# One list of beats for slots, half tiles and solve steps, with scattered slot sums and a wide product for U

**Profile.** One profiled execution on the slowest core, in us unless ns is written; L12 is line 12 of the kernel. 1 busy time (PEld: TensorE's weight loads), 2 busy tenths in 40 slices (PEclk: granted clock), 3 DMA queues, 4 the chain that ended last, 5 costly groups with the idle time before them and its releaser, 6 DMA issues.

```text
span 530.1 us, 13627 instructions
## 1 busy us (share of the span) xinstructions
PE 427.3 (81%) x3799; PEld 337.3 (64%) x3800; DVE 382.5 (72%) x880; ACT 258.3 (49%) x663; POOL 251.7 (47%) x290
## 2 busy tenths in 40 slices
PE   0383375895108999979999899989999999999994
PEld 0383132562105989969897699887777777777772
DVE  0968885799604556786577866567888888888886
ACT  2342079000003666736675366676656566565652
POOL 5054087778775222422215231235656565656561
PEclk9999878755557999989999899999999999999998
DMA  6960011113111555525545255541111111111111
GB/s 112 362 273 1 0 40 45 45 46 119 50 50 58 171 161 168 165 79 159 175 155 175 64 177 164 163 144 37 35 40 35 40 37 38 41 34 42 32 44 27
DMA packets 48618, 50.36 MB, mean 95 GB/s; under 512 B 8528, under 2 KB 36048, under 8 KB 48208
## 3 DMA queue, kind: packets, MB, share of 16 engines
q1 hardware_dynamic: 44496, 41.64, 25.5%
q0 software_dynamic: 4096, 8.40, 5.1%
HBM read 34.02 MB, written 15.99 MB: 94 GB/s over the span
## 4 chain that ended last, share of the span: by engine, by line
PE 63%; POOL 15%; DVE 10%; issue 5%; ACT 3%; DMA 2%; SPq 1%; DVEq 0%; ACTq 0%; POOLq 0%
POOL slot_x L403 14%; PE ps L1004 11%; PE ps L1034 11%; PE ps L1055 8%; PE ps L988 7%; PE ps L1067 6%; PE ps L1081 6%; PE ps L1102 4%; PE ps L1087 3%; PE ps L1048 2%; DMA xs<-x 2%; PE ps L1000 2%; DVE tmp L797 1%; PE ps L1062 1%; ACT xn L475 1%
## 5 line engine op out<-in xcount | busy, mean ns | idle before, releaser
L791 DVE TENSOR_TENSOR tmp<-ps,GY 128x1920 f32<-128x1920 f32 (+14 forms) x60 | 73.5, 1225 | 78.5 <-PE ps L988 74.2
L415 POOL TENSOR_TENSOR KP<-KT 128x960 f32 (+29 forms) x45 | 57.9, 1290 | 132.5 <-PE ps L988 132.3
L988 PE MATMUL ps<-KP,headsum 128*128 128x512 f32 (+7 forms) x176 | 77.6, 559 | 44.1 <-POOL KP L415 23.4
L403 POOL DMA_INDIRECT slot_x<-xn,pos x64 | 74.8, 1169 | 38.3 <-issue 19.2
L1004 PE MATMUL ps<-xn,ksq 128*128 128x128 f32 x584 | 78.6, 279 | 0.0
L1034 PE MATMUL ps<-pj_sb,xn 128*128 x576 | 77.6, 278 | 0.0
L988 PEld LDWEIGHTS ps<-KP,headsum 128*128 128x128 f32 x176 | 33.1, 220 | 68.3 <-POOL KP L415 27.2
L1004 PEld LDWEIGHTS ps<-xn,ksq 128*128 128x128 f32 x584 | 72.5, 196 | 4.5 <-issue 3.1
L797 DVE SCALAR_TENSOR_TENSOR tmp<-tmp,powr 128x1792 f32<-128x1792 f32 (+13 forms) x56 | 73.9, 1319 | 1.6
L431 POOL DMA_INDIRECT gy<-slot_y,ix x64 | 62.7, 980 | 19.3 <-issue 10.1
L516 ACT COPY xn<-ps 128x128 f32<-128x128 f32 x74 | 19.7, 267 | 105.0 <-PE ps L1000 104.9
(11 more groups left out here) (143 smaller groups left out, 650.0 us busy)
## 6 DMA issues: line engine op xcount, KB each, us to landing
ksq<-fcT SPq DMA_DIRECT2D x76, 256.0 KB, 2.8
xn<-slot_x SPq DMA_DIRECT2D x76, 64.0 KB, 2.2
slot_y<-xn SPq DMA_DIRECT2D x72, 64.0 KB, 2.5
slot_x<-KT SPq DMA_DIRECT2D x2, 2048.0 KB, 11.6
xs<-x SPq DMA_DIRECT2D x8, 256.0 KB, 7.5
pj_sb<-pjT SPq DMA_DIRECT2D x1, 2048.0 KB, 18.8
out<-tmp SPq DMA_DIRECT2D x128, 16.0 KB, 1.4
slot_x<-xn,pos POOLq DMA_INDIRECT x64, 2.2
```

What stands on the lines that cost most here:

```text
L403: g.indirect_dma_start(out=slot_x, out_offset=bass.IndirectOffsetOnAxis(ap=pos[:, i, k:k + 1], axis=0), in_=xn[:, i, :], in_offset=None).t ...
L415: g.tensor_tensor(kp_of(s), KT[:, s + 1:TB, cols], KT[:, s:s + 1, cols].to_broadcast([P, n, QB]), ALU.mult).then_inc(kp_made, 1)
L791: v.tensor_tensor(prod[:, 0:n] if s else gathered, gram.to_broadcast([P, n, 2, QB]), GY[:, s:s + 1, :, cols].to_broadcast([P, n, 2, QB]), ...
L988: ins = mm(gram_of(s)[:, t * QB:(t + m) * QB], headsum[:, :], flat(kp_of(s)[:, t:t + m, :]), start=True, stop=True)
```

**Timings so far.**

| what | value |
|---|---|
| three runs | 526.57, 529.68, 532.01 us (median 529.68) |
| profiled execution, span | 530.1 us (its own time isn't among the three) |
| busy TensorE matmul | 427.3 us, 81% |
| busy TensorE weight load | 337.3 us, 64% |
| busy VectorE | 382.5 us, 72% |
| busy ScalarE | 258.3 us, 49% |
| busy GpSimd | 251.7 us, 47% |
| mean granted TensorE clock | 0.916 |
| chain that ended last | TensorE 63%, GpSimd 15%, VectorE 10% |

**Computes.**

```python
def step(S, inp):                       # attention: scan over 1024 tokens
    q_t, k_t, v_t = inp                 # q = k = rmsnorm per head; v = -(xn @ W.T)
    S = S * lam
    err = v_t - jnp.einsum('bhk,bhkv->bhv', k_t, S)
    S = S + beta * (k_t[..., :, None] * err[..., None, :])
    o_t = jnp.einsum('bhk,bhkv->bhv', q_t, S)
    return (S, o_t)
attn = _layernorm(static_out + o_dyn.reshape(B, L, D), o_norm_w, o_norm_b)

def _mlp(x, w_fc, w_proj):
    return jnp.square(jax.nn.relu(x @ w_fc.T)) @ w_proj.T
for e in range(E):                      # combine is zero but for the two picks
    out = out + _mlp(flat, w_fc[e], w_proj[e]) * combine[:, e:e + 1]
out = out + _mlp(flat, shared_fc, shared_proj)
x = x + attn + ffn
```

**Modification.** The slot loop, the tile loop and the solve's last three quarters become one list, `PLAN`, written out without loops: each beat may hold a slot, a half tile and solve steps. The shared MLP moves out of the tile loop to the time before the slots. Each slot row carries its weight and its target row (`ROW` = 130), the weighted results are scattered to `slot_y` by token (`send`), and come back in eight plain loads, added at the end. U is moved by one product of VectorE with a 0/1 mask (`u_out`) in place of four copies on two engines; the key weights are multiplied into `kn` once. Grams alternate between two PSUM banks in chunks of eight columns, and stand ahead of the update. There are 71 slots in place of 72, and input and output move in larger pieces on two queues.

```diff
-SPQ = [24, 24, 24]
+SLOTS = (TOPK * T + E * (P - 1)) // P
+ROW = D + 2
+FIRST_HALF = 18
+STEP_BEATS = 60
+def beats():
+    steps = (QT - 1) * ST
+    out, done, h = [], 0, 0
+    ready = {0: 0}
+    while h < 2 * NT or len(out) < SLOTS:
+        j = len(out)
+        upto = min(steps, -(-steps * (j + 1) // STEP_BEATS))
+        ks = [ST + n for n in range(done, upto)]
+        done = upto
+        for k in ks:
+            if k % ST == ST - 1:
+                ready[k // ST] = j + 2
+        half = None
+        if h < 2 * NT and j >= FIRST_HALF:
+            q = h // (2 * NT // QT)
+            if q in ready and j >= ready[q]:
+                half, h = h, h + 1
+        out.append((j if j < SLOTS else None, half, ks))
+    return out
...
 # GpSimd
+            def send(t):
+                pool.wait_ge(xg_in[t % XG], (t // XG + 1) * 16)
+                if t >= NY:
+                    pool.wait_ge(y_out[t % NY], t // NY * 16)
+                g.tensor_tensor(ixf[:, :], xg[t % XG][:, D + 1:ROW], pad_row[:, t:t + 1], ALU.add).then_inc(ixf_made, 1)
...
+                pool.wait_ge(ys_made, t + 1)
+                g.indirect_dma_start(out=slot_y, out_offset=bass.IndirectOffsetOnAxis(ap=ix[t % NY][:, 0:1], axis=0),
+                                     in_=ys[t % NY], in_offset=None).then_inc(y_out[t % NY], 16)
...
 # VectorE
-            def g_out(i, u, r):
-                dve.wait_ge(u_ps, i * 4 + (r * 2 + 2))
-                for b in range(2, B):
-                    rows = slice(b * TS, (b + 1) * TS)
-                    ins = v.tensor_copy(UX[u][rows, b, :], psU[u][rows, :])
-                ins.then_inc(uv_made, 1)
+            def u_out(h):
...
+                dve.wait_ge(u_ps, h + 1)
+                if h >= 2:
+                    dve.wait_ge(r_ps, h - 1)
+                v.tensor_tensor(UX[h % 2][:, :, :], psU[h // 2 % 2].unsqueeze(1).to_broadcast([P, B, D]),
+                                sel[:, h % 2, :].unsqueeze(2).to_broadcast([P, B, D]), ALU.mult).then_inc(ux_made, 1)
...
+            waiting = []
+            for j, (t, h, ks_) in enumerate(PLAN):
+                if h is not None and h % 2 == 0 and h:
+                    norm_a(h // 2 - 1)
+                for k in waiting:
+                    solve(k)
+                waiting = ks_
...
+                if h is not None:
+                    u_out(h)
+                    mask_state(h)
...
 # TensorE, ahead of the slots
+            for i in range(EARLY):
+                shared(i)
+            for n in range(4):
+                keys(2 * n)
+                keys(2 * n + 1)
...
+                shared(EARLY + n)
...
+            for k in range(ST):
+                gram(k)
+                shared(EARLY + 4 + k)
+                if 5 <= k < 5 + NT // FACT:
+                    key_norms(k - 5)
+            for i in range(EARLY + 4 + ST, NT):
+                shared(i)
...
 # TensorE, the list
+            for j, (t, h, ks_) in enumerate(PLAN):
+                if t is not None and t + 1 < SLOTS:
+                    up(t + 1)
+                if h == 0:
+                    static_tile(0)
+                if h is not None:
+                    u_rows(h)
+                if t is not None:
...
+                    if t + 2 < SLOTS:
+                        to_T(t + 2)
+                    down(t)
+                if h is not None:
+                    decayed()
+                for k in ks_:
+                    gram(k)
+                if h is not None:
+                    update(h)
+                if h is not None and h % 2 and h + 1 < 2 * NT:
+                    static_tile(h // 2 + 1)
```

More of the change, by code:

```diff
@@ L50, with chunks @@
 QB = NB // QT
-SLOTS = TOPK * NT + E
-AHEAD = 4
+ST = TB - 1
+SLOTS = (TOPK * T + E * (P - 1)) // P
+ROW = D + 2
+XG, NY, NW = 6, 4, 4
 HG = 4
 GW = D // HG
-SPQ = [24, 24, 24]
 FACT = 4
+NG = 4
+GT = NT // NG
+SCG = 16
+EARLY = 9
 LN_EPS = 1e-5
 RMS_EPS = float(np.finfo(np.float32).eps)
[L60 to L69, removed]
+LOW = -3.0e38
+MASKS = 8
+CONSTS = 1 + 1 + 1 + 3 + 4 + 1 + 1 + 1 + TB + 1
+FIRST_HALF = 18
+STEP_BEATS = 60
+BACK = 4
+def chunks(s):
+    n = TB - 1 - s
+    most = 512 // QB
+    return [(lo, min(most, n - lo)) for lo in range(0, n, most)]
+chunk_at = [0]
+for k_ in range(QT * ST):
+    chunk_at.append(chunk_at[-1] + len(chunks(k_ % ST)))
+def beats():
[16 more added lines that the diff above has]
+        out.append((j if j < SLOTS else None, half, ks))
+    assert done == steps
+    return out
+PLAN = beats()
+NF = NT // 4
+FINISH = {j: n for n, j in enumerate(range(SLOTS + BACK, len(PLAN))) if n < NF - 1}
 class Count:
@@ L104, in build @@
         GY = sb("GY", [P, TB, 2, NB])
+        wst = [sb(f"wst{k}", [P, FF]) for k in range(NW)]
+        pj_sb = sb("pj_sb", [P, E, FC, D])
         w_sb = sb("w_sb", [P, D])
@@ L147, in build, with flat @@
         ysd = sb("ysd", [P, 1])
-        turn = sb("turn", [P, 1])
+        ix = [sb(f"ix{i}", [P, 1], U32) for i in range(NY)]
+        ixf = sb("ixf", [P, 1])
+        sh = sb("sh", [P, 4, FF])
+        shr, shs = [sh[:, n, :] for n in range(2)], [sh[:, 2 + n, :] for n in range(2)]
+        def flat(ap):
+            return ap.rearrange("p a b -> p (a b)")
         at = [0]
@@ L162, in build @@
         upto, need = scratch(E, NT), scratch(E, NT)
-        slot_no, owner_f = scratch(SLOTS + AHEAD), scratch(SLOTS + AHEAD)
-        past = scratch(SLOTS + AHEAD, E)
+        slot_no, owner_f = scratch(SLOTS), scratch(SLOTS)
+        past = scratch(SLOTS, E)
         pos_f = scratch(NT, TOPK)
[L167 to L175, removed]
@@ L191, in build @@
[L191 to L197, removed]
+        squares_of = GY[:, :, :, :].rearrange("p t g c -> p (t g c)")[:, 0:NT * D]
+        ks = KPs[:, 0:2 * NT * H].rearrange("p (a b) -> p a b", a=2)
@@ new lines, in build, with behind_scatter @@
+        ksq = pj_sb[:, :, :, :].rearrange("p e f d -> p (e f d)")
+        at_x = [0]
+        xn_flat = flat(xn[:, :, :])
+        def behind_scatter(n):
+            at_x[0] += n
+            assert at_x[0] <= NT * ROW
+            return xn_flat[:, at_x[0] - n:at_x[0]]
+        xg = [behind_scatter(ROW) for _ in range(XG)]
+        xT = [behind_scatter(P) for _ in range(2)]
+        hr = [behind_scatter(FF) for _ in range(2)]
+        hs = [behind_scatter(FF) for _ in range(2)]
+        ys = [behind_scatter(D) for _ in range(NY)]
@@ L212, in build @@
[L212 to L219, removed]
+        psgram = [bank(0), bank(1)]
+        psU = [bank(2)[:, 0:D], bank(3)[:, 0:D]]
+        psX, psY = bank(4)[:, 0:P], bank(4)[:, P:P + D]
@@ L268, in build, with row_bcast @@
-        block = ctx.enter_context(nc.Block())
[L270 to L285, removed]
+        def row_bcast(ap, n):
+            return ap.rearrange("(o k) -> o k", o=1).to_broadcast([n, ap.shape[0]])
@@ new lines, in _ @@
+            sp.wait_ge(owner_made, 1)
+            for t in range(NW):
+                load_weights(t)
+            sp.wait_ge(fac_ps, NT // FACT)
+            sp.dma_start(pj_sb[:, :, :, :], pjT).then_inc(routed_in, 16)
+            for s_ in scattered:
+                sp.wait_ge(s_, SCG * 16)
+            sp.wait_ge(kn_made, 1)
+            sp.wait_ge(xnT_ps, NT // 4)
+            sp.wait_ge(sq_made, NG)
+            for t in range(XG):
+                load(t)
+            for t, _, _ in PLAN:
+                if t is not None and t + NW < SLOTS:
+                    sp.wait_ge(h_ps, t + 1)
+                    load_weights(t + NW)
+                if t is not None and t and t - 1 + XG < SLOTS:
+                    sp.wait_ge(ys_made, t)
+                    sp.wait_ge(ix_made, t)
+                    load(t - 1 + XG)
@@ new lines, in _ @@
+            for k in range(NY):
+                sp.wait_ge(y_out[k], len(range(k, SLOTS, NY)) * 16)
+            sp.wait_ge(sh_ps, NT)
+            sp.wait_ge(kp_made, QT * ST)
+            for n in range(NF):
+                for k in range(TOPK):
+                    rows = slot_y[k * T + 4 * n * P:k * T + 4 * (n + 1) * P, :].rearrange("(i p) d -> p i d", p=P)
+                    sp.dma_start(back[n][:, 4 * k:4 * k + 4, :], rows).then_inc(back_in[n], 16)
+            for n in range(NF):
+                sp.wait_ge(out_made, n + 1)
+                for b in range(B // 2):
+                    store_out(sp, n, b)
@@ new lines, in _ @@
+            g.memset(R[:, :, :], 0.0).then_inc(pass_zero, 1)
+            for r in range(2):
+                g.memset(YS[r][:, :, :], 0.0).then_inc(pass_zero, 1)
+            pool.wait_ge(onb_in, 16)
+            for n in range(NG):
+                pool.wait_ge(xn_made, n + 1)
+                pool.wait_ge(xna_made, n + 1)
+                tl = slice(n * GT, (n + 1) * GT)
+                g.tensor_tensor(xs[:, tl, :], xs[:, tl, :], onb_sb[:, :].unsqueeze(1).to_broadcast([P, GT, D]),
+                                ALU.add).then_inc(xs_made, 1)
@@ new lines, in sum_back @@
+            def sum_back(n):
```

(210 more changed lines are left out.)

898 lines of the change are left out of this document (350 added, 548 removed).

**Effect.** Slower: a run takes 7.8% more time than it did.

The changed kernel took 570.53 us (median of 4 runs, 567.91 to 572.92) against 530.78 us before (four runs too, one more than the table above had); the ratio is 1.0778 (95% interval 1.0733 to 1.0824). It is 40 us slower. The profiled execution took 567.91 us, its span is 566.1 us.

A forecast was written before the change was run, and what follows sets the result against it. The prediction took VectorE, at about 5 us a beat against TensorE's 4.1, to bound the mixed beats. Its sum was 167 + 50 + 208 + 40 + 31 + 6 = 502 us, range 474 to 532.

The forecast's parts named there:

- up to the slots: Early stretch of normalising, routing and scattering, now with grams and shared MLP interleaved: forecast to end near 167 us, as before.
- 42 mixed beats: Beats after the first 18, each holding a slot, a half tile and three quarters of a step: forecast 208 us.
- VectorE needs about 5 us a mixed beat, 208 us in all: In the 42 mixed beats VectorE sets the pace at about 5 us each, above TensorE's 4.1 us.
- 2.1 + 1.34 + 0.8 = 4.2: VectorE's work per mixed beat: 2.1 us step and add, twice 0.67 wide product and mask, 0.8 half a normalisation.
- 0.7 us while the update runs: In a mixed beat, VectorE idles some 0.7 us between wide product and mask.
- The first 18 beats hold slots and steps: 2.7 us each as before: First 18 of the list's 82 beats: 2.7 us each, from the earlier 194/72, 50 us in all.
- Eleven beats without steps take 3.6 us (40): After the mixed beats, eleven beats without solve steps take 3.6 us each, 40 us in all.
- eleven lone half tiles: Near the end of the list, eleven half tiles standing alone take 2.8 us each, 31 us in all.
- last sums: At the kernel's end, the last sums and stores take 6 us.
- About 84 of 170 us leave: Moving the shared MLP's two lines (42.7 and 41.7 us) out of the last stretch leaves a half tile 1.35 us of TensorE.
- mostly idle: TensorE before the change, up to 166 us, while inputs are normalised, routed and scattered; busy 22 of 55 us there.
- The strongest way to slower: VectorE and TensorE wait in turn: 6 us a mixed beat, 3.3 a lone half, end near 550; slower by over 1%: 0.12.

**Why the prediction was wrong.**

The forecast was 502 us (474 to 532), faster; the kernel took 570.5, slower by 7.8%. Taken by stretches of the profiled span, the 64 us between forecast and span are: 7 fewer up to the slots, 17 more in the first 18 beats, 40 more in the 42 mixed beats, 5 more in the beats of a slot and a half tile, 10 more in the lone half tiles and the end.

**Main cause, shown.** In the changed list TensorE and VectorE hand each beat to each other in order, and two things that the change placed stretch that chain: grams that stand ahead of the state's update on TensorE, and key products of GpSimd that now run against VectorE's norm as well as its solve. With the grams put behind the update alone the kernel took 549.6 us; with the key products cut to one column alone 537.0; with both 526.2, which is below the kernel before. The first took away waiting of VectorE (48.4 to 32.4 us for the update in the mixed beats), the second work of VectorE (182 to 163 us there). That the products act by contention is shown by the run that replaced them with clears of the same columns, which only write: 540.4 us, the norm's scale fell from a mean of 998 to 354 ns in the mixed beats, and those took 225.1 us, as with the products cut (225.4). The Trainium skill (SBUF — State Buffer, section "Who interferes with whom") states that a VectorE instruction with two SBUF inputs contends with a GpSimd instruction that reads SBUF, and not with one that only writes; the 998 and 354 ns agree.

The two causes are not all of the miss. With both removed the profiled span was 528.5 us, still 26 over the forecast: 9 in the first 18 beats, 10 in the mixed ones, 5 in the beats of a slot and a half tile and 11 in the lone half tiles and the end, less 8 up to the slots. Some of that is named below; the rest stays open.

**"VectorE needs about 5 us a mixed beat, 208 us in all": the step that failed.** It took 5.9 us, 248 us in all. The busy part was right (forecast 2.1 + 1.34 + 0.8 = 4.2, measured 182.5/42 = 4.3), though only by luck, because contention filled it up; in the run with both causes removed it is 163.7/42 = 3.9. The term that was mis-sized is the idle time of VectorE in a beat, put at 0.7 us while the update runs. It is (249 - 182.5)/42 = 1.6 us, and the 0.9 us more are 38 of the 40 us that the mixed beats lost. The mask alone waits 48.4/42 = 1.15 us for the update. The sum placed the update right behind the wide product, when the diff has slot matmuls and grams ahead of it in TensorE's queue. With the grams behind, that wait is 32.4/42 = 0.77, so that 0.7 was near what the wait costs when little stands ahead of the update. The rest of the 1.6 had no place in the sum: 13.1/42 = 0.31 us are waits for U's rows, on TensorE behind a slot's matmuls.

**"The first 18 beats hold slots and steps: 2.7 us each as before": failed too.** They took 67 us, not 50. The price came from a stretch in which GpSimd made little but key products and had time to spare (busy 57 of 194 us). Now it also sums and casts indices and scatters each slot's result, and the chain of waits between 172 and 213 us runs on it; a sum of one element per partition took 1.80 us where VectorE was at work on the solve. With the slot sums stored by another queue this stretch took 61.5 us, with the products cut 58.4. So some 8 of the 17 us stayed when the products were gone, and no run shows to what they are due.

**"Eleven beats without steps take 3.6 us (40)": below its own terms.** The forecast had TensorE at 2.7 + 1.35 = 4.1 us in a beat of a slot and a half tile, which would have given 45 us. They took 44.6. The eleven lone half tiles were put at 2.8 us, and ten of them took 3.36 each; the last sums were put at 6 us, and after the half tiles some 10 were left.

**"About 84 of 170 us leave" with the shared MLP: true of TensorE, not of the time.** The move ahead cost no time that shows, as forecast: the slots start at 160 us, with TensorE busy (48.5 + 42.6)/110 = 83% of the time from 50 to 160 us. (Before the change it was busy 79.6 of the first 166 us, so that "mostly idle" was too much.) But a half tile that stands alone didn't become shorter. With all half tiles behind the slots each took 3.06 us at a granted clock of 0.50 (1.2 GHz), against 2.66 us with the shared MLP beside it: the state's path from rows to product, update and mask then sets the time, with 0.71 to 0.84 us from the start of one to the next, and TensorE waits in between. Two of the four are eight matmuls, which took 0.65 us there and 0.42 to 0.43 at the full clock; so an estimate for the full clock is 3.06 - 2 x 0.23 = 2.6 us, about as long as before. Forecast was 2.8 us. The new way of moving U is part of that path, and the runs don't tell its share. Here, what left TensorE counted only where something else filled its place.

**"The strongest way to slower" was the one that came.** It named the mutual wait of the two engines at 6 us a mixed beat, 3.3 us a lone half tile and a time near 550, and everything slower together had a chance of only 0.12. The beat was 5.9 and the lone half tile 3.36; the missing 20 us are mostly the first 18 beats, which were not part of it. That the beat came so close is in part luck: GpSimd, whose products alone were worth 23 us of the mixed beats, appeared neither in this rival nor in the sum.

**Mixing itself is not the fault.** With the half tiles taken out of the slots' beats the kernel took 610.6 us. Without it slots, steps and half tiles take 448 us from the first slot on, against 364 before the change: the parts lost 84 us, and mixing gave back 40 of them.

Open: the wide product was not undone by itself; its 0.68 us is what was forecast, so it explains none of the miss, but whether four copies on two engines would be quicker on this path was not tried. Nor was the spacing of the steps, three in four beats whatever their width. The granted clock is a third point: in the mixed beats it was 0.50 for 41 of 248 us, and for 17 with the products cut, with or without the grams behind; what that is worth by itself no run shows.

**What to carry to other kernels.**

When two loops are merged into one list, sum the path that goes from engine to engine through one beat, with all that stands ahead of each link in every in-order queue, and not the work per engine. Put what the state waits for ahead of what can wait: the grams' place alone was worth 21 us. And look at what GpSimd reads while VectorE works: the norm's scale took 344 ns beside GpSimd's fetches, 354 with its clears and a mean of 998 with its key products, so a duration holds only for the company in which it was measured.

**What the runs showed of the hardware that was not expected.**

A VectorE operation on 128 elements with both inputs in SBUF (the norm's subtract-and-scale) took 0.42 to 1.54 us in the 16 cases in which a key product of GpSimd ran beside it, and 0.35 to 0.48 us in the other 16. Clears of the same columns by GpSimd left it at 354 ns, and in the kernel before 30 of 32 ran beside a fetch of rows by GpSimd and took 344 ns.

It works the other way too. A GpSimd sum of one element per partition took 0.18 to 0.20 us when no VectorE operation ran at its start, or when VectorE multiplied grams out of PSUM. When it began inside the solve's scale-and-add, which has both inputs in SBUF, it took 0.25 to 1.86 us (15 cases, mean 0.90).

With all half tiles behind the slots TensorE was busy 132 of 193 us in short pieces between waits. The granted clock fell from 1.00 to 0.50 as they began and stayed there to the end, and the same eight matmuls of 128 columns took 0.65 us instead of 0.42.
